# Hand-fetched row tiles: two by SP and one by ScalarE in each turn of 20 groups, in place of one by SP in 12

**Profile.** How to read it: one execution, slowest core, us unless ns; L and a number is a source line. 1 busy time by engine, 2 the same in 40 slices (tenths; PEclk the granted TensorE clock), 3 DMA queues, 4 the chain that set the end, 5 groups by cost and what they waited for, 6 DMA issues and landing times.

```text
span 2057.0 us, 64055 instructions
## 1 busy us (share of the span) xinstructions
PE 1682.9 (82%) x21415; PEld 1050.0 (51%) x21415; DVE 1481.3 (72%) x3588; ACT 548.7 (27%) x1215; POOL 1474.6 (72%) x1556
## 2 busy tenths in 40 slices
PE   5787888788888778887888988888898898888884
PEld 5444444454444445444545555555555555555554
DVE  4666676666767667676667777778687777778777
ACT  3222222122222212222222323223232232322236
POOL 3777777777777777777777777777777777777730
PEclk8889989888898988999989999999899999999998
DMA  8444444444444444444444444444444444444423
GB/s 319 114 116 118 116 117 116 118 117 116 118 117 117 117 117 117 117 117 117 117 116 116 117 117 119 118 117 117 117 118 117 118 117 117 119 116 118 116 60 128
DMA packets 138339, 248.70 MB, mean 121 GB/s; under 512 B 58864, under 2 KB 86400, under 8 KB 137952
## 3 DMA queue, kind: packets, MB, share of 16 engines
q0 software_dynamic: 74256, 202.87, 34.6%
q1 hardware_dynamic: 57088, 34.46, 5.9%
q10 hardware_dynamic: 6608, 6.55, 0.9%
HBM read 230.64 MB, written 13.11 MB: 118 GB/s over the span
## 4 chain that ended last, share of the span: by engine, by line
POOL 53%; issue 21%; PE 9%; DVE 8%; DMA 5%; ACT 2%; DVEq 1%; POOLq 0%; ACTq 0%; SPq 0%
POOL near_X L551 53%; DVE near_prod L779 4%; DMA near_X<-up_rows,edges 4%; PE near_tpw_ps L601 2%; PE near_layers_ps L578 1%; PE near_sum_ps L625 1%; PE near_sum_ps L622 1%; DVE near_prod L775 1%; PE up_ps L408 1%; PE near_layers_ps L569 1%; PE near_sum_ps L636 1%; DMA x<-x_cm_dram 1%; DVEq L785 0%; PE near_layers_ps L1355 0%; PE near_layers_ps L1420 0%
## 5 line engine op out<-in xcount | busy, mean ns | idle before, releaser
L551 POOL DMA_INDIRECT near_X<-up_rows,edges x1547 | 1462.8, 946 | 504.5 <-issue 492.0
L779 DVE TENSOR_TENSOR near_prod<-near_tpw_ps,near_X 128x384 f32<-128x384 f32 x1564 | 791.7, 548 | 0.0
L775 DVE TENSOR_TENSOR near_prod<-near_tpw_ps,near_X 128x256 f32<-128x256 f32 x782 | 327.2, 418 | 446.5 <-DMA near_X<-up_rows,edges 347.8
L702 ACT ACTIVATE near_hid<-near_layers_ps 128x512 f32<-128x512 f32 x588 | 351.1, 597 | 1064.0 <-PE near_layers_ps L578 970.0
L601 PE MATMUL near_tpw_ps<-table,near_hid 64*128 64x256 f32 x3126 | 502.2, 430 | 13.9 <-DVE near_prod L779 13.4
L622 PE MATMUL near_sum_ps<-near_prod,near_hot 128*24 128x256 f32 x3130 | 267.9, 415 | 246.8 <-DVE sums L789 239.0
L601 PEld LDWEIGHTS near_tpw_ps<-table,near_hid 64*128 64x128 f32 x3126 | 300.8, 200 | 157.9 <-issue 77.1
L625 PE MATMUL near_sum_ps<-near_prod,near_hot 128*24 128x128 f32 x9378 | 361.1, 289 | 0.0
L625 PEld LDWEIGHTS near_sum_ps<-near_prod,near_hot 128*24 128x24 f32 x9378 | 296.8, 110 | 80.6 <-issue 19.8
L578 PE MATMUL near_layers_ps<-near_hid,table 64*64 64x256 f32 x3136 | 290.3, 444 | 3.9 <-ACT near_hid L702 3.9
L622 PEld LDWEIGHTS near_sum_ps<-near_prod,near_hot 128*24 128x24 f32 x3130 | 62.6, 103 | 399.6 <-issue 346.1
(11 more groups left out here) (154 smaller groups left out, 649.3 us busy)
## 6 DMA issues: line engine op xcount, KB each, us to landing
near_X<-up_rows SPq DMA_DIRECT2D x2048, 1.0 KB
near_X<-up_rows,edges POOLq DMA_INDIRECT x1547
rbf<-rbf_in_dram SPq DMA_DIRECT2D x196, 64.0 KB
x<-x_cm_dram SPq DMA_DIRECT2D x12, 512.0 KB, 14.0
up_rows<-up_sb ACTq DMA_DIRECT2D x12, 512.0 KB, 9.7
out_dram<-fin_y SPq DMA_DIRECT2D x12, 512.0 KB, 2.9
edges<-edges_in_dram SPq DMA_DIRECT2D x196, 20.0 KB
table<-table_dram SPq DMA_DIRECT2D x1, 998.0 KB, 9.7
```

The lines of the kernel that those rows point to most:

```text
L551: pool.indirect_dma_start(out=X[u][:, t, :], out_offset=None, in_=up_dram[:, :], in_offset=bass.IndirectOffsetOnAxis(ap=idx[u][:, t:t + 1] ...
L702: nc.scalar.activation(out[:, :].rearrange("p (r n) -> p r n", r=2), hid_ps, ACT.Silu).then_inc((act1, act2, act3)[layer], 1)
L775: nc.vector.tensor_tensor(prod[u % 2][:, t, 0::7, :], tpw_ps[b][:, 0:n, 0::3, :], X[u][:, from_t, 0:C].unsqueeze(2).to_broadcast([P, n, 2, ...
L779: done = nc.vector.tensor_tensor(prod[u % 2][:, t, 1 + 3 * v:4 + 3 * v, :], tpw_ps[b][:, 0:n, 1 + v:2 + v, :].to_broadcast([P, n, 3, C]), ...
```

**Starting point.**

- median of 3 runs: 2063.98 us (2063.33 to 2064.05)
- profiled execution: 2059.06 us, span 2057.0 us
- busy share: TensorE, VectorE, GpSimd, ScalarE: 82%, 72%, 72%, 27%
- granted TensorE clock, mean: 0.918 of full speed
- chain that ended last: GpSimd 53%, issue 21%, TensorE 9%, VectorE 8%, DMA 5%, ScalarE 2%
- gathers by GpSimd: 1547, mean 946 ns
- rows fetched by SP: 2048 (16 tiles)

**Reference program.**

```python
up0, up1 = h0 @ W_up0, einsum('ncx,cd->ndx', h1, W_up1)     # rows of 256 floats per node
r = silu(edge_rbf @ M1); r = silu(r @ M2); r = silu(r @ M3)
tpw = (r @ M4).reshape(-1, 4, C)
x0, x1 = up0[snd], up1[snd]                                 # the gather
m0e = tpw[:, 0] * x0 * sh0[:, None] + tpw[:, 3] * einsum('ecx,ex->ec', x1, sh1) * inv3
m1e = tpw[:, 1][:, :, None] * x0[:, :, None] * sh1[:, None, :] + tpw[:, 2][:, :, None] * x1 * sh0[:, None, None]
msg0, msg1 = segment_sum(m0e, rcv, n), segment_sum(m1e, rcv, n)
...                                                         # per node: products, norms, layernorm
```

**Modification.** A turn has 20 groups, and three groups of it have one tile fetched row by row: groups 9 and 19 by SP in 10 bundles of 12 or 16 rows, group 14 by ScalarE in 32 bundles of four rows. ScalarE issues two bundles in each of 16 of the 20 groups: in two of every four groups one between the second and the third SiLU and one behind the copy of the strips, in the other two both together behind the third SiLU. In the first turn ScalarE fetches none. That is 28 tiles in place of 16. Node buffers that were double are single, and the last but one tile of nodes uses a product buffer.

```diff
-TURN = 3
-BUNDLES = SLOTS * TURN - 1
+
+TURN = 5
+HANDS = (9, 19, 14)
+BY_SP = (0, 1)
+BUNDLES = 10
 
...
-def bundle(q):
-
-    return P // 4 * q // BUNDLES * 4, P // 4 * (q + 1) // BUNDLES * 4
+def bundle(q, of):
+
+    return P // 4 * q // of * 4, P // 4 * (q + 1) // of * 4
+
+
+def hand_at(m, phase, groups):
+
+    if phase not in HANDS or (isinstance(m, int) and SLOTS * TURN * m + phase >= groups - 1):
+        return None
+    j = HANDS.index(phase)
+    return j if j in BY_SP or not (isinstance(m, int) and m < 1) else None
...
-        X = [sb(f"X{s}", [P, TG + (s == SLOTS - 1), F]) for s in range(SLOTS)]
+        X = [sb(f"X{s}", [P, TG + (s in [phase % SLOTS for phase in HANDS]), F]) for s in range(SLOTS)]
         hand_idx = sb("hand_idx", [1, P], I32)
+        act_idx = sb("act_idx", [1, P], I32)
         hid = sb("hid", [P, 4 * P])
-        node.b.append(hid[:, :].rearrange("p (j n) -> p j n", j=J))
...
+        spare = prod[G % 2][:, :, :, :].rearrange("p t k c -> p (t k c)")
+        for buffers, late in ((node.a, spare[:, 0:J * P].rearrange("p (j n) -> p j n", j=J)),
+                              (node.a_sq, spare[:, J * P:7 * P].rearrange("p (j n) -> p j n", j=3)),
+                              (node.vv, spare[:, 7 * P:8 * P]),
+                              (node.b, hid[:, :].rearrange("p (j n) -> p j n", j=J))):
+            buffers.append(late)
...
+        ACT_BUNDLES = 32
+
+        def hand_rows(j, s):
+
+            of = BUNDLES if j in BY_SP else ACT_BUNDLES
+            return sum(bundle(q, of)[1] - bundle(q, of)[0] for q in range(s, of, 2))
 
         def in_hand(u, m, r):
 
-            return r == TURN - 1 and u == SLOTS - 1 and not (isinstance(m, int) and m >= sz.hand_tiles)
+            return hand_at(m, SLOTS * r + u, G) is not None
+
+        def gathers(u, m, r):
+
+            g = SLOTS * (TURN * m + r) + u
+            mine = [phase for phase in HANDS if phase % SLOTS == u]
+            late = sum(HANDS.index(phase) not in BY_SP for phase in mine) if not (isinstance(m, int) and m < 1) else 0
+            here = TG * r + full(g) - sum(phase <= SLOTS * r + u and hand_at(m, phase, G) is not None for phase in mine)
+            return (TG * TURN - len(mine)) * m + (here + late)
...
-                if phase == 2 and not (isinstance(m, int) and m >= sz.hand_tiles):
-                    sp.dma_start(hand_idx[:, :], hand_in[bass.ds(m, 1), :]).then_inc(hand_idx_in, 16)
-                if phase >= SLOTS - 1 and not (isinstance(m, int) and m >= sz.hand_tiles):
-                    fetch_rows(m, phase - SLOTS + 1)
-                if phase < 2 and not (isinstance(m, int) and m < 1):
-                    fetch_rows(m - 1, BUNDLES - 2 + phase)
-
-            def fetch_rows(n, q):
+                for j in BY_SP:
+                    q = (phase - HANDS[j] + BUNDLES - 3) % (SLOTS * TURN)
+                    n = m if phase <= HANDS[j] + 2 else m + 1
+                    if HANDS[j] + 2 >= SLOTS * TURN and phase <= HANDS[j] + 2 - SLOTS * TURN:
+                        n = m - 1
+                    elif HANDS[j] + 2 >= SLOTS * TURN:
+                        n = m
+                    if isinstance(n, int) and (n < 0 or hand_at(n, HANDS[j], G) is None):
+                        continue
+                    if q < BUNDLES:
+                        fetch_rows(j, n, q)
+                for j in BY_SP:
+
+                    if (phase + 1 - HANDS[j] + BUNDLES - 3) % (SLOTS * TURN) == 0 and hand_at(m, HANDS[j], G) is not None:
+                        sp.dma_start(hand_idx[:, :],
+                                     hand_in[bass.ds(m * len(HANDS) + j, 1), :]).then_inc(hand_idx_in, 16)
+
+            def fetch_rows(j, n, q):
 
 
                 if q == 0:
-                    sp.wait_ge(hand_idx_in, 16 * (n + 1))
+                    sp.wait_ge(hand_idx_in, 16 * (len(BY_SP) * n + j + 1))
                     clear(sp, fetches_cleared)
-                begin, end = bundle(q)
+                begin, end = bundle(q, BUNDLES)
                 _loads, rows = nc.values_load_multi_w_load_instructions(
                     hand_idx[0:1, begin:end], engines=(mybir.EngineType.SP,), min_val=0, max_val=sz.rows - 1,
                     skip_runtime_bounds_check_because="sources are rows of x, as for the gathers")
                 for p, row in zip(range(begin, end), rows):
-                    sp.dma_start(X[SLOTS - 1][p:p + 1, TG, :],
-                                 up_dram[bass.ds(row, 1), :]).then_inc(by_hand[q % 2], 16)
+                    sp.dma_start(X[HANDS[j] % SLOTS][p:p + 1, TG, :],
+                                 up_dram[bass.ds(row, 1), :]).then_inc(by_hand[j][q % 2], 16)
...
                     silu(1, ni, nu)
+
+                    if u in (0, SLOTS - 1):
+                        fetch_rows(m, SLOTS * r + u, (0,))
                     silu(2, ni, nu)
+                    if u not in (0, SLOTS - 1):
+                        fetch_rows(m, SLOTS * r + u, (0, 1))
                 if k is not None and u == 0:
                     node.take(act, k, 0, tile_ps, k)
                 if k is not None and u == SLOTS - 1 and not (static and g == G - 1):
                     node.give(act, k, 0, tile_ps)
                 if not (static and not 1 <= g <= G):
                     copy_strips(g - 1, (u - 1) % 2)
+                if u in (0, SLOTS - 1) and not (static and g + 1 >= G):
+                    fetch_rows(m, SLOTS * r + u, (1,))
                 if static and g == G - 1:
                     node.take(act, sz.early, 1, late_ps[sz.early], 0)
+
+            def fetch_rows(m, phase, part):
+
+                due, turn = HANDS[-1], SLOTS * TURN
+                n = m + 1 if phase > due else m
+                if isinstance(n, int) and hand_at(n, due, G) is None:
+                    return
+                if phase == due + 1 and 0 in part:
+                    act.dma_start(act_idx[:, :],
+                                  hand_in[bass.ds(n * len(HANDS) + len(HANDS) - 1, 1), :]).then_inc(act_idx_in, 16)
+                step = (phase - due - 3) % turn
+                if step >= ACT_BUNDLES // 2:
+                    return
+                if step == 0 and 0 in part:
+                    act.wait_ge(act_idx_in, 16 * n)
+
+                    if not (isinstance(m, int) and m < 1):
+                        act.wait_ge(prod_done, BANKS * (turn * m + due + 1))
+                    clear(act, act_fetches_cleared)
+                begin, end = bundle(2 * step + part[0], ACT_BUNDLES)[0], bundle(2 * step + part[-1], ACT_BUNDLES)[1]
+                _loads, rows = nc.values_load_multi_w_load_instructions(
+                    act_idx[0:1, begin:end], engines=(mybir.EngineType.Activation,), min_val=0, max_val=sz.rows - 1,
+                    skip_runtime_bounds_check_because="sources are rows of x, as for the gathers")
+                for p, row in zip(range(begin, end), rows):
+                    act.dma_start(X[due % SLOTS][p:p + 1, TG, :],
+                                  up_dram[bass.ds(row, 1), :]).then_inc(by_hand[len(HANDS) - 1][p // 4 % 2], 16)
...
-                    turn = TG * TURN - (u == SLOTS - 1)
-                    dve.wait_ge(gathered[u], 16 * (turn * m + TG * r + full(g) - in_hand(u, m, r)))
+                    dve.wait_ge(gathered[u], 16 * gathers(u, m, r))
                     at_least(dve, summed, g - 1)
                 if b == BANKS - 1 and in_hand(u, m, r):
                     from_t = slice(TG - 2, TG + 1, 2)
+                    j = hand_at(m, SLOTS * r + u, G)
                     for s in range(2):
-                        dve.wait_ge(by_hand[s], 16 * hand_rows[s] * (m + 1))
+                        dve.wait_ge(by_hand[j][s], 16 * hand_rows(j, s) * (m + (j in BY_SP)))
...
-        "hand_in": src_p[TURN * SLOTS - 1::TURN * SLOTS, TG - 1, :],
+        "hand_in": np.stack([src_p[min(turn + phase, sz.groups - 1), TG - 1, :]
+                             for turn in range(0, sz.groups, SLOTS * TURN) for phase in HANDS]),
```

More of the change, by code:

```diff
@@ L62, in __init__ @@
         self.early = self.tiles - LATE
-        self.hand_tiles = self.rounds // TURN
         self.node_from = self.rounds - self.early
@@ L498, in edges_near @@
         cells_cleared = sem("cells_cleared")
-        hand_idx_in, by_hand = sem("hand_idx_in"), [sem(f"by_hand{s}") for s in range(2)]
+        hand_idx_in = sem("hand_idx_in")
+        by_hand = [[sem(f"by_hand{j}_{s}") for s in range(2)] for j in range(len(HANDS))]
+        act_idx_in, act_fetches_cleared = sem("act_idx_in"), sem("act_fetches_cleared")
         n_in = 2
-        hand_rows = [sum(bundle(q)[1] - bundle(q)[0] for q in range(s, BUNDLES, 2)) for s in range(2)]
+        ACT_BUNDLES = 32
+        def hand_rows(j, s):
+            of = BUNDLES if j in BY_SP else ACT_BUNDLES
+            return sum(bundle(q, of)[1] - bundle(q, of)[0] for q in range(s, of, 2))
         def in_hand(u, m, r):
```

(9 more changed lines are left out.)

**Outcome.** New time over old: 1.0101, so slower.

The changed kernel takes 2084.68 us (median of four runs, 2080.86 to 2086.05) against 2064.02 us before: ratio 1.0101, 95% interval 1.0089 to 1.0113. It is slower by 20.7 us, where 14 us less was forecast.

A forecast was written before the change was run, and what follows sets the result against it. GpSimd was taken to bound the kernel, 1547 gathers at 1.25 us; twelve fewer save 15 us, with the added SP and ScalarE work about covered by waits, so most of it was expected: 2050 us, 8 in 10 within 2046 to 2086 us.

The forecast's parts named there:

- GpSimd sets the end and twelve gathers are worth 15 us: Gathers on GpSimd: 1547 at 1.25 us each set the end; issuing 1535 takes 15 us off the path.
- SP has room for its rows: On SP: two extra rows per group, about 0.4 us each, fit into its wait of 523 us.
- ScalarE's rows add about 1.5 us per group: On ScalarE: eight rows hold the copy up to 2.7 us, four hold the next SiLU some 2 us; about 1.5 us per group.
- the slack behind 1120 us is 1.0 plus 0.6 us per group, "about enough": VectorE behind 1120 us: waits of 1.0 us for gathers plus 0.6 us for TensorE per group about cover ScalarE's delay.
- the sum: Per group behind 1120 us: ScalarE's delay of about 1.5 us set against VectorE's waits of 1.0 plus 0.6 us.
- The way to the other side: ScalarE's issues cost more than SP's, or both delay each other: second-half groups 0.4 us longer, 2091 us; slower 0.36.

**Why the prediction was wrong.**

The main cause: ScalarE sits in a loop with TensorE (three SiLUs and the copy of the strips per group, each waited for), and issuing rows holds it for about 0.4 us a row. In the groups with node work this loop became slower than GpSimd: 10.31 us per group, against 9.82 us where ScalarE fetched only ahead of the node work and 9.89 us in the kernel before. Over the 76 groups measured the loss is 37 us against the first of these, which eats the 15 us of the removed gathers and leaves the kernel 20.7 us slower. With ScalarE's fetches left out the kernel took 0.9981 of the time before; with them only ahead of the node work 0.9950; with ScalarE held by activations of nearly the same length and no fetch at all 1.0077; with all fetches 1.0101.

What these 76 groups cost TensorE can be read from two rows, first before, then after the change (the stretch, its length, then busy us and instructions of TensorE, its weight loads, VectorE, ScalarE and GpSimd, then TensorE's mean granted clock; the rest is DMA):

```profile
1211.75:1963.35 751.60, 644.77 (x8438) 407.03 (x8440) 581.46 (x1407) 217.60 (x551) 568.41 (x602) 0.95 0.42 117
```

```profile
1205.24:1988.63 783.39, 670.73 (x8438) 412.75 (x8440) 586.52 (x1406) 214.16 (x552) 574.27 (x608) 0.92 0.41 115
```

The stretch grew by 31.8 us. TensorE's waits for ScalarE in it grew from 10.6 to 97.7 us, but its other waits, for VectorE above all, fell from 96.0 to 14.1 us, so that it stood still only 5.8 us longer in all. The other 26.0 us are the same 8438 matmuls taking longer, at a mean granted clock of 0.92 instead of 0.95. The waiting for ScalarE was thus nearly covered; the slower matmuls that came with it were not. This is read from one execution of each kernel; no run changed the clock alone.

- **That GpSimd sets the end and twelve gathers are worth 15 us** was right, as long as nothing else is slower. With half of ScalarE's rows left out (the bursts of eight) and the same 1535 gathers the kernel took 2047.99 us against 2062.19 us before, 14.2 us less.
- **That SP has room for its rows** was right: with SP's 19 tiles alone the kernel took 2058.35 us against 2062.19 us, and after the change SP still waits 389.4 us. The Trainium skill (Trainium Kernel Development and Optimization, Key Constraints) says that the queues of SP, ScalarE and GpSimd share the same 16 DMA engines and that issuing from several engines saves issue time only. No run here shows the sharing; of the issue time the traces show that eight rows took 3.15 us on ScalarE and 3.13 us on SP.
- **That ScalarE's rows add about 1.5 us per group** was too much for the waiting that was meant. From 1120 to 1980 us TensorE waits 66.7 us for the copy of the strips (34 times, 2.0 us each; up to 2.7 us was forecast, with 1.2 us ahead of the rows as on SP, where on ScalarE it was 0.29 us) and 16.6 us for SiLUs ahead of layers 2 and 3; 83.3 us in 84 groups are 1.0 us per group.
- **That the slack behind 1120 us is 1.0 plus 0.6 us per group, "about enough"** is the step that failed, in two terms. VectorE's wait for gathers (88.0 us, the 1.0 us per group) is slack: work behind the gathers may come later without being missed. Its wait for TensorE (51.5 us, the 0.6 us) is not; it is the very thing that ScalarE's delay lengthens, and it went to 143.8 us while the wait for gathers went to 3.4 us. And the sum had no term for TensorE's clock: the matmuls of a group took 8.83 instead of 8.48 us, 0.34 us more. Without the 0.6 us the sum would have been 1.5 us of delay against 1.0 us of slack, 0.5 us per group too much, near the measured 0.42 us (10.31 against 9.89 us). That is partly luck: the waiting was smaller than the 1.5 us, and the slower clock, which the sum did not hold, made up for it.
- **That halves add up** was assumed by me in the experiments too, and is wrong. The bursts of eight alone took 2050.82 us, the fours alone 2047.99 us, against 2062.19 us before; both together lose 20.7 us. A delay on a loop that isn't the slowest costs nothing up to the slack, and shows beyond it. With the bursts alone VectorE still waited 34.0 us for gathers from 1120 to 1980 us, but TensorE's own wait for VectorE, 84.0 us before the change, was down to 14.8 us. With the fours behind the copy added TensorE waited only 16.2 us for SiLUs, yet 76 groups took 780.6 instead of 751.0 us, and 18.1 us of that are again longer matmuls (676.0 against 657.9 us, granted clock 0.91 against 0.93).
- **The way to the other side** was named with the right size (0.4 us per group longer than before; it is 0.42 us) and the right half, but not with its cause: ScalarE's issues do not cost more than SP's (3.15 against 3.13 us for eight rows, 3.48 us at most from 1120 to 1960 us), and twelve rows of SP took 4.87 us in the mean there, 4.91 us before the change.

How much of the loss would be left at an undiminished clock is open. Behind a pause of 1.81 us TensorE's granted clock was 0.50 for 5.5 us, and a layer 4 half took 2.08 instead of 1.13 us; behind another pause of 1.81 us the clock stayed at 1.00. Over 1120 to 1980 us the mean granted clock was 0.92 with all of ScalarE's rows, 0.95 before the change, and 0.96 with the fours alone.

**What to carry to other kernels.**

Work given to an idle engine is free only where that engine is off the loop that comes next. "Idle 73%" says little; count, per group, how long the new work holds the operation that someone waits for, and set it against the wait for the bottleneck alone, in the stage where that wait is smallest. Waits of the same engine for the loop that you are about to lengthen are no slack. Two delays that are each free may not be free together. And where TensorE is the one made to wait, look at its matmuls behind the pause as well: here they lost 26.0 us, while its standing still grew by 5.8 us.

**What the runs showed of the hardware.**

Issuing single-row DMAs with addresses from registers held ScalarE 3.15 us for eight rows, as it did SP (3.13 us); it shows as no busy time in the profile, and an activation behind it waits with "issue" as its releaser (3.55 us). I had not expected so short a pause to go with a change of TensorE's clock: the granted clock was 1.00 from 1707 to 1712 us, TensorE stood still for 1.81 us up to 1712.54 us, and the clock was 0.50 from 1712.5 to 1718 us. It was not so each time: behind the pause of 1.81 us that ended at 1504.67 us the clock was 1.00 up to 1510 us.
